# Seven destination blocks of a graph network, cut 4-4-4-4-4-3-2 instead of 4-4-4-4-3-3-3

## Chip, cores and metric

The kernel runs on one core of one Trainium2 chip. The metric is the time of one execution on the device in microseconds (us); a measurement is the median of several executions. TensorE (PE) does matrix products, VectorE (DVE) and ScalarE (ACT) elementwise work, GpSimd (POOL) helps at the start, SyncE (SP) issues transfers.

## What is computed

The reference pushes 3125 nodes with 128 features through four graph blocks over one list of 100000 edges, each closed by a residual sum and a layer norm:

```python
x = layernorm(x + gcn(x))            # one graph convolution, parametric relu
x = layernorm(x + sage(x))           # two mean-aggregating layers
x = layernorm(x + gru4(x))           # four message steps, each with a GRU cell
x = layernorm(x + gcn2(x))           # two graph convolutions, gated
# every layer holds one aggregation: agg = segment_sum(m[src], dst, 3125)
```

## The kernel before

First (to about 274 us of the span) the kernel builds a dense table of edge counts, `AT`, in 16-bit floats: 25 chunks of 125 source nodes by 3125 destination nodes. From then on an aggregation is a plain product of the features with that table. Features are held as two 16-bit parts (`pin`, a main part and a remainder), so each aggregation is 25 chunks x 2 parts of matmuls.

There are ten stages: `prep`, and then nine with an aggregation each: `gcn0`, `sage1`, `sage2`, three `gru`, `gru_last`, `gcn1`, `gcn2`. A stage goes through the 3125 destinations in seven blocks; `BLOCKS` (L43) says how many chunks of 125 destinations each block has. For a block b:

- `spmm(s, b)` (L1014, matmuls at L1029): 50 matmuls, each 125 sources x 128 features against as many columns as the block has destinations (500 for 4 chunks, 375 for 3), summed in one of two banks. It needs `parts_done` of those source blocks whose chunks it reads.
- ACT copies the sum to `AG` (L1198), which has one buffer: this waits until the dense product of the block before is done.
- `dense(s, b)` (L1034): products with the layer's weights (L1060, L1063, in the GRU stages L1052 to L1055). It waits for `AG`, and for `dense_free` or, in the GRU stages, `pre_n` of the block before, since these read the banks that it writes.
- DVE does the rest (`elem`, L739): bias, gates, layer norm (`norm`, L723), and splits the result into the two parts (`split2`, L733, L735 and L736), which ends in `parts_done`. In the GRU stages the new state is turned on TensorE in between (`turn_new`, L1067, L1078).
- In `gru_last` DVE's order for a block is: the two steps that end in `pre_n` (L804, L806), three steps to the new state (L811 to L813), then, after `turn_new`, the residual (L823), the layer norm, a scaling (L825), the split, and an update of the table's diagonal (`loops`, L698). Only then comes L804 of the next block.
- In `gcn2` DVE's order is `rest(b+1)` (L829, L836 and L837), then `elem(b)` (L797, norm up to L730); then SP stores the block (L372). The buffers alternate, so `rest(b+1)` waits until block b-1 is stored.

TensorE's order is written out by hand. In the middle of a stage it is `spmm(b+1)`, `dense(b)`, `turn_new(b-1)`. At the border of two stages the first two blocks of the next stage are started on the source chunks that are ready:

```python
sooner, early, late = START[NB - 4], START[NB - 2], START[NB - 1]   # L1092: 12, 19, 22
...
    spmm(s + 1, 0, 0, sooner)      # L1116, between spmm(s, 6) and dense(s, 6)
    dense(s, 6)
    spmm(s, 0, sooner, early)      # L1096, now in the next stage
    turn_new(s - 1, NB - 2)
    spmm(s, 1, 0, early)
    turn_new(s - 1, NB - 1)
    spmm(s, 0, early, late)
    spmm(s, 1, early, late)
    spmm(s, 0, late)               # waits for the parts of block 6
    spmm(s, 1, late)
```

In the last stage `spmm(9, 6)` is done in two halves, before and after `dense(9, 5)`.

Of the kernel before, what the change touches and what calls it, by code (L numbers as in the profile page):

```python
# [39 lines left out]
HALF = 0.5  # L40

ROUND = 12582912.0
BLOCKS = (4, 4, 4, 4, 3, 3, 3)  # L43
START = [sum(BLOCKS[:b]) for b in range(len(BLOCKS))]
NB, CPB = len(BLOCKS), max(BLOCKS)
assert sum(BLOCKS) == NC and WT * WP == NWIN and NWIN % QW == 1 and GS == 128 and WC == P
SCALE = 4096.0
# [4 lines left out]
def chunks_of(b):  # L52
    return BLOCKS[b]

# [1232 lines left out]
```

## Time and profile before

| | |
|---|---|
| median of 3 runs | 1090.76 us (1090.67 to 1091.73) |
| the profiled execution | 1091.72 us, of which 1089.9 us are its span |
| PE busy | 944.1 us, 87% of the span |
| DVE busy | 560.4 us, 51% |
| ACT busy | 301.0 us, 28% |
| granted TensorE clock, mean | 0.892 of full speed |
| the matmuls of `spmm` (L1029) | 3150, 612.3 us |

The table is built in the first quarter, in which DVE leads. From about 288 us TensorE leads, nearly without a pause. Times in rows are microseconds from the start of the span, unless marked ns.

### The profile page before, as it was taken

What the parts mean: (1) busy time and instruction counts of PE and PEld (TensorE: products, weight loads), DVE (VectorE), ACT (ScalarE), POOL (GpSimd) and SP (SyncE); (2) the same over time, 40 slices, a digit from 0 to 9 for tenths busy, and PEclk for the clock granted to TensorE, in tenths of its full rate; (3) what the DMA queues carried; (4) which work ended last, traced back from release to release, by engine and by line L of the source; (5) the groups of instructions that cost most, each with busy time, mean ns of one, the idle gap of its engine ahead of it and who ended that gap; (6) DMA issues with size and microseconds to landing.
All of it is one profiled execution on the core that took longest, in us unless ns stands there. A gap on an engine that the chain in (4) does not pass through costs nothing.

```text
span 1089.9 us, 15069 instructions
## 1 busy us (share of the span) xinstructions
PE 944.1 (87%) x5426; PEld 568.1 (52%) x5427; DVE 560.4 (51%) x1368; ACT 301.0 (28%) x412; POOL 37.0 (3%) x47
## 2 busy tenths in 40 slices
PE   5565566555599999999999999999999999899995
PEld 4455555444356556556545544554555455356453
DVE  7699989766636623256422322332333257534454
ACT  1114667999011111112122211221221234200000
POOL 2111210110000000000000000000000000000000
PEclk9566655555799999999999999999999999999998
DMA  4100000000000000000100000000000000000001
GB/s 113 39 10 9 14 14 10 9 9 0 7 24 27 22 1 2 8 19 20 36 1 1 1 15 1 1 1 15 1 1 6 26 13 24 12 1 1 17 20 31
DMA packets 21353, 15.82 MB, mean 15 GB/s; under 512 B 1522, under 2 KB 20398, under 8 KB 21302
## 3 DMA queue, kind: packets, MB, share of 16 engines
q1 hardware_dynamic: 20118, 12.49, 4.1%
q0 software_dynamic: 1184, 2.62, 0.9%
q8 instruction: 35, 0.57, 0.2%
q14 instruction: 16, 0.13, 0.0%
HBM read 10.96 MB, written 3.99 MB: 14 GB/s over the span
## 4 chain that ended last, share of the span: by engine, by line
PE 75%; DVE 10%; issue 5%; DMA 4%; ACT 4%; POOL 0%; ACTq 0%; DVEq 0%; POOLq 0%; SPq 0%
PE windows L1029 51%; PE windows L986 5%; PE windows L1052 4%; DVE arena L640 4%; PE windows L1053 4%; PE windows L1060 2%; ACT counts L1148 2%; PE windows L1054 2%; PE windows L1055 2%; DMA arena<-in_edges,arena 2%; ACT windows L1154 1%; DMA out<-arena 1%; PE bank L1078 1%; PE windows L1063 1%; PE bank L1088 1%
## 5 line engine op out<-in xcount | busy, mean ns | idle before, releaser
L1029 PE MATMUL windows<-counts,arena 125*128 125x500 f16 (+1 forms) x3150 | 612.3, 353 | 5.6 <-DVE arena L736 5.6
L1029 PEld LDWEIGHTS windows<-counts,arena 125*128 125x128 f16 x3150 | 306.4, 97 | 288.6 <-issue 10.8
L986 PE MATMUL windows<-arena 125*128 125x125 f16 x1088 | 116.7, 290 | 85.4 <-DVE arena L640 55.1
L640 DVE TENSOR_TENSOR arena<-arena 125x2000 f16<-125x2000 f16 x136 | 155.9, 1196 | 27.2 <-PE windows L986 25.3
L986 PEld LDWEIGHTS windows<-arena 125*128 125x128 f16 x1088 | 100.5, 133 | 101.0 <-DVE arena L640 83.1
L1148 ACT ACTIVATE counts<-windows 126x1000 f32 (+1 forms) x78 | 79.0, 1013 | 74.9 <-PE windows L986 74.9
L735 DVE TENSOR_SCALAR arena<-bank 125x512 f16<-125x512 f32 (+1 forms) x21 | 13.3, 634 | 156.0 <-PE bank L1078 156.0
L1198 ACT ACTIVATE arena<-windows 128x500 f32<-128x500 f32 (+1 forms) x42 | 22.6, 537 | 209.7 <-PE windows L1055 129.3
L1154 ACT ACTIVATE windows<-arena 128x1000 f32<-128x1000 f32 x76 | 76.5, 1007 | 2.4
L779 DVE TENSOR_TENSOR arena<-windows,arena 125x512 f32<-125x512 f32 (+1 forms) x14 | 8.9, 634 | 86.8 <-PE windows L1063 86.8
L1052 PE MATMUL windows<-arena 128*128 128x500 f32 (+1 forms) x112 | 51.4, 539 | 1.8 <-DVE arena L806 1.6
L1053 PE MATMUL windows<-arena 128*128 128x500 f32 (+1 forms) x112 | 51.0, 537 | 0.0
L769 DVE SCALAR_TENSOR_TENSOR arena<-windows,arena 125x128 f32<-125x128 f32 x50 | 14.2, 344 | 61.9 <-PE windows L1060 61.9
L804 DVE SCALAR_TENSOR_TENSOR arena<-windows,arena 128x500 f32<-128x500 f32 (+1 forms) x28 | 19.1, 681 | 49.3 <-ACT arena L1219 48.7
L1198 ACT ACTIVATE arena<-windows,arena 128x500 f32<-128x500 f32 (+1 forms) x21 | 13.2, 627 | 109.5 <-PE windows L1060 58.0
L1060 PE MATMUL windows<-arena 128*125 128x128 f32 x250 | 39.8, 277 | 3.4 <-DVE arena L797 3.4
L1228 ACT ACTIVATE arena<-arena 125x4 f32<-125x4 f32 (+1 forms) x28 | 8.3, 297 | 116.9 <-DVE arena L726 116.9
L1060 PEld LDWEIGHTS windows<-arena 128*125 128x125 f32 x250 | 35.7, 191 | 7.6 <-issue 4.2
L1222 ACT ACTIVATE arena<-arena 128x500 f32<-128x500 f32 (+1 forms) x28 | 18.7, 667 | 57.0 <-DVE arena L806 57.0
L413 POOL DMA_INDIRECT arena<-in_edges,arena x18 | 28.2, 1564 | 183.9 <-DVE arena L570 181.1
L1053 PEld LDWEIGHTS windows<-arena 128*128 128x128 f32 x112 | 21.2, 189 | 20.8 <-issue 14.7
L1193 ACT ACTIVATE arena<-arena 128x500 f32<-128x500 f32 (+1 forms) x14 | 8.0, 575 | 82.8 <-PE windows L1063 82.8
(250 smaller groups left out, 722.4 us busy)
## 6 DMA issues: line engine op xcount, KB each, us to landing
arena<-in_x SPq DMA_DIRECT2D x1, 1562.5 KB
arena<-in_x SPq DMA_DIRECT2D x4, 250.0 KB
x<-arena SPq DMA_DIRECT2D x4, 250.0 KB
arena<-x SPq DMA_DIRECT2D x4, 250.0 KB
out<-arena SPq DMA_DIRECT2D x4, 250.0 KB
gate_weights<-counts SPq DMA_DIRECT2D x1, 768.0 KB, 3.6
arena<-gate_weights SPq DMA_DIRECT2D x4, 192.0 KB
arena<-in_whht SPq DMA_DIRECT2D x4, 192.0 KB
```

The source lines that it names most:

```text
L413: pool.indirect_dma_start(to, None, edges_d, bass.IndirectOffsetOnAxis(ap=IDX[:, h:h + 1], axis=0)).then_inc(S["gather_in"], 16)
L640: dve.tensor_tensor(LM[:, r, :, 0:P, :], IO2.rearrange("p (a n) k -> p a n k", a=1).broadcast_to([P, SB, P, 2]), key.rearrange("p (j a k) ...
L986: pe.matmul(to[i], LM[:, r, i // 2, :, i % 2], LM[:, r, SB // 2 + i // 2, 0:WC, i % 2], start=False, stop=False, skip_group_check=True).th ...
L1029: i = pe.matmul(agg, part[:, k, :], AT[:, k, o_:o_ + m], start=k == 0 and q == 0, stop=k == NC - 1 and q == len(pin) - 1)
L1052: pe.matmul(ps[2 + g][:, 0:m], WCG[:, g * D:(g + 1) * D], AG[:, 0:m], start=True, stop=False)
L1053: pe.matmul(ps[2 + g][:, 0:m], WHH[:, g * D:(g + 1) * D], xt, start=False, stop=True)
L1054: pe.matmul(ps[4][:, 0:m], WCG[:, 2 * D:3 * D], AG[:, 0:m], start=True, stop=True)
L1055: i = pe.matmul(ps[5][:, 0:m], WHH[:, 2 * D:3 * D], xt, start=True, stop=True)
L1060: i = pe.matmul(ps[2][0:P, j * D:(j + 1) * D], AG[:, j * P:(j + 1) * P], WA, start=True, stop=True)
L1148: act.activation(ATX[:, :, bass.ds(q * (QW * W), QW * W)].rearrange("p c (m d) -> p c m d", d=W), eight(half)[0:P + 1].rearrange("p m (d c ...
L1154: act.activation(eight(half), ZR.rearrange("p (a b) -> p a b", a=1).broadcast_to([128, QW, WC]), ACT.Copy).then_inc(S["zeroed"], 1)
L1198: act.activation(AG[:, 0:m], agg, ACT.Copy, scale=scale).then_inc(S["ag_ready"], 1)
```

## The change

One line. The seven blocks have 4, 4, 4, 4, 4, 3 and 2 chunks instead of 4, 4, 4, 4, 3, 3 and 3. All that is derived from `BLOCKS` follows: block 4 goes from 375 to 500 columns, block 5 stays at 375, block 6 goes from 375 to 250; `early` goes from 19 to 20 and `late` from 22 to 23, `sooner` stays 12. The number of blocks, and of instructions that are made once a block, is the same.

```diff
-BLOCKS = (4, 4, 4, 4, 3, 3, 3)
+BLOCKS = (4, 4, 4, 4, 4, 3, 2)
```

## Rows read from the trace of the kernel before

**Rows 1.** Busy time of each engine by stretch: PE, PEld, DVE, ACT, POOL, clock, DMA.

```profile
288.00:400.00 112.00, 111.87 (x612) 61.81 (x613) 60.62 (x192) 12.14 (x26) 0.00 (x0) 0.98 0.06 18
...
545.00:851.00 306.00, 306.00 (x1390) 161.40 (x1389) 93.26 (x147) 61.17 (x106) 0.00 (x0) 1.00 0.02 5
851.00:955.00 104.00, 98.94 (x451) 51.21 (x450) 57.94 (x171) 34.64 (x48) 0.00 (x0) 0.98 0.05 15
955.00:1050.00 95.00, 95.00 (x522) 51.85 (x521) 40.28 (x127) 5.83 (x11) 0.00 (x0) 1.00 0.03 8
1050.00:1090.00 40.00, 28.43 (x181) 18.41 (x179) 20.34 (x85) 3.88 (x9) 0.00 (x0) 0.88 0.10 28
```

**Rows 2.** Groups of instructions by form: count, busy us, mean ns of one, idle before.

```profile
L1029 PE MATMUL windows<-counts,arena 125*128 125x500 f16 x1800 | 392.1, 376 | 5.6 <-DVE arena L736 5.6
L1029 PEld LDWEIGHTS windows<-counts,arena 125*128 125x128 f16 x3150 | 306.4, 97 | 288.6 <-issue 10.8 <-DVE arena L736 3.1
L1029 PE MATMUL windows<-counts,arena 125*128 125x375 f16 x1350 | 220.2, 323 | 0.0
```

**Rows 3.** Timeline of `prep`: start, us, engine, line, operation [idle before, releaser].

```profile
293.88 0.75 DVE L736 SCALAR_TENSOR_TENSOR arena<-arena 125x512 f16<-125x512 f32 x1
...
295.84 0.62 DVE L736 SCALAR_TENSOR_TENSOR arena<-arena 125x384 f16<-125x384 f32 x1
...
296.51 14.19 PEld L1029 LDWEIGHTS windows<-counts,arena 125*128 125x128 f16 x68 [0.19 <-DVE arena L736]
```

**Rows 4.** Timeline of `gru_last` and the border behind it, TensorE.

```profile
896.99 0.60 PE L1078 MATMUL bank<-arena 128*125 128x128 f32 x4
897.43 8.15 PE L1029 MATMUL windows<-counts,arena 125*128 125x375 f16 x50
905.66 0.87 PE L1052 MATMUL windows<-arena 128*128 128x375 f32 x2
909.51 0.60 PE L1078 MATMUL bank<-arena 128*125 128x128 f32 x4
...
917.94 0.82 PE L1052 MATMUL windows<-arena 128*128 128x375 f32 x2
...
921.75 0.49 PE L1078 MATMUL bank<-arena 128*125 128x128 f32 x3
...
928.90 0.87 PE L1052 MATMUL windows<-arena 128*128 128x375 f32 x2 [1.59 <-DVE arena L806]
...
935.72 0.49 PE L1078 MATMUL bank<-arena 128*125 128x128 f32 x3
...
945.12 0.59 PE L1078 MATMUL bank<-arena 128*125 128x128 f32 x3 [0.86 <-DVE arena L813]
...
945.55 2.70 PE L1029 MATMUL windows<-counts,arena 125*128 125x500 f16 x12
...
950.69 4.27 PE L1029 MATMUL windows<-counts,arena 125*128 125x500 f16 x12 [2.44 <-DVE arena L736]
```

**Rows 5.** The clock there, by stretch, columns as in the first group.

```profile
951.00:952.00 1.00, 1.00 (x4) 0.39 (x3) 0.09 (x1) 0.00 (x0) 0.00 (x0) 0.50 0.18 52
```

**Rows 6.** Timeline of the end of `gcn2`, TensorE and DVE.

```profile
1039.15 1.13 DVE L797 SCALAR_TENSOR_TENSOR arena<-windows,arena 125x128 f32<-125x128 f32 x4 [1.12 <-PE windows L1060]
...
1050.60 1.13 DVE L797 SCALAR_TENSOR_TENSOR arena<-windows,arena 125x128 f32<-125x128 f32 x4 [0.98 <-PE windows L1060]
...
1060.54 1.13 DVE L797 SCALAR_TENSOR_TENSOR arena<-windows,arena 125x128 f32<-125x128 f32 x4
...
1069.14 0.56 DVE L836 TENSOR_TENSOR arena<-arena 125x384 f32<-125x384 f16 x1 [4.39 <-DMA out<-arena]
...
1077.56 0.56 DVE L836 TENSOR_TENSOR arena<-arena 125x384 f32<-125x384 f16 x1 [3.48 <-DMA out<-arena]
...
1079.07 0.87 DVE L797 SCALAR_TENSOR_TENSOR arena<-windows,arena 125x128 f32<-125x128 f32 x3
...
1082.54 0.87 DVE L797 SCALAR_TENSOR_TENSOR arena<-windows,arena 125x128 f32<-125x128 f32 x3
```

## Prediction

> **What bounds the kernel now.** First the busy time by stretch [rows 1]. From 288 us on TensorE is the bound: it is busy for 306.00 of 306 us in the plain GRU stages and for 95.00 of 95 us in the stretch after 955. It pauses in two places only: `gru_last`, 851 to 955 us, with 98.94 of 104 us, and the end of `gcn2`, 1050 to 1090 us, with 28.43 of 40. So a change that leaves TensorE's work alone can win or lose only there, and at the very start, where the stretch from 288 us still lacks 0.13 us.
>
> Second, what one matmul costs [rows 2, 4]. 50 matmuls of 375 columns take 8.15 us from the first start to the last end; less the 0.323 us of one, over 49 steps, that is 159.7 ns from start to start. 12 of 500 columns take 2.70 us, which by the same sum is 211 ns. 125 columns more cost 51 to 52 ns, so 250 columns should cost 108 ns, an estimate from these two rows.
>
> Third, the timeline of `gru_last` [rows 4]. A `turn_new(b-1)` starts at 896.99 and the `dense` after it at 905.66, and in between TensorE has one 375-column `spmm`. The row's bracket names what it waits for in the later case: L806, the end of `pre_n`. That is DVE's long chain for a block: residual, norm, scaling, split, diagonal, and only then the gate steps of the next block. From one start to the other I call it the chain, and read its length by the chunks of (the block that is finished, the block whose gates follow):
> - (4, 4): 896.99 to 905.66, 8.67 us.
> - (4, 3): 909.51 to 917.94, 8.43 us.
> - (3, 3): 921.75 to 928.90, 7.15 us.
>
> So a chunk less in the finished block saves 1.28 us, and a chunk less in the next gates 0.24 us. What covers the chain is the `spmm` in between, and it is cover that the new sizes move.
>
> Fourth, the clock. After the pause of 2.44 us at 950.69 the next 12 matmuls take 4.27 us, where 12 before it took 2.70 [rows 4]; the granted clock is 0.50 there, the lower of the two levels, 1.2 GHz [rows 5]. That costs 1.57 us. After the pause of 1.59 us at 928.90 no such thing is seen.
>
> **The change part by part.**
>
> *TensorE's work: nothing.* Columns are 3125 as before, and cost goes by a fixed part for each matmul and a part for each column; both counts stay (350 matmuls in a stage). Bounds: below, no gain, as there are as many instructions; above, a 250-column matmul could be held up by its weight load, which has 97 ns on average [rows 2] against 108. I take 0 and keep the rest as a rival.
>
> *`prep`: +0.4 us.* TensorE has caught up with DVE at block 4: its load at 296.51 waits for L736 of that block, which ends at 296.46 [rows 3]. The block before ended at 294.63, so three chunks took 1.83 us; a fourth costs at most a third of that, 0.6, and at least the three instructions' growth, about 0.3. I take 0.4. Then nothing waits any more.
>
> *The plain stages: nothing.* Their cover for block 5 falls from 50 x 160 = 8.0 to 50 x 108 = 5.4 us. In the plain GRU stages, 306 us without a pause [rows 1], the chain is only split and gates: the residual, the norm, the scaling and the diagonal, most of its steps, are not in it. If that cover did not suffice, each 0.1 us of it would cost 0.3 us over three stages. In `gcn0` I find the new state of block 4 about as late as TensorE gets to it; bounds 0 and 0.3, I take 0.1.
>
> *`gru_last`, pause by pause*, start to start, with 0.43 us for four transposes (897.43 less 896.99) and 0.33 for three:
> - `dense(3)` and `dense(4)` now each wait 8.67 - 0.43 - 7.99 = 0.25. The first is then covered by a 500-column `spmm` (10.57): -0.25.
> - `dense(5)` waits for the (4, 3) chain, now under the 375-column `spmm(6)`: 8.43 - 0.43 - 7.99 = 0. After, block 4 has four chunks: the chain is (4, 4), and `spmm(6)` takes 5.40: 8.67 - 0.43 - 5.40 = 2.84. So +2.84.
> - `dense(6)` is covered by 24 matmuls of 500 columns, 5.07, in both. The chain is (3, 3) now, and 7.15 - 0.33 - 5.07 = 1.75 is the pause; then it is (4, 3): 8.43 - 0.43 - 5.07 = 2.93. So +1.18.
> - `turn_new(6)`: from 935.72 to 945.12 is 9.40 us, against 0.33 and 38 matmuls, 8.04: a pause of 1.03. After, block 6 has a chunk less in its two gate steps (0.24) and in four more steps of that kind, so about 8.7, against 0.33 and 40 matmuls, 8.46: none. So -1.03.
> - The first matmul that needs block 6: 945.12 to 950.69 is 5.57, against 0.43 and 2.54: 2.60. After, 5.57 less 1.28 for a chunk, against 0.22 and 2.54: 1.53. So -1.07.
>
> Together +1.67. What is behind that last pause shrinks from 12 matmuls to 8, so the copy of the first sum is late by about 0.2: +1.9. To this comes the clock. The stretch at 0.50 behind the last pause should go with the pause, which falls below the 1.59 us after which none is seen: -1.57. But the two pauses before `dense(5)` and `dense(6)` are 2.84 and 2.93 us, longer than the 2.44 that brought the clock down. Bounds: nothing, and 1.57 each, 3.1. The nearest row is the one of 2.44, so I take more than half: 2.3. The stage: 1.9 - 1.57 + 2.3 = +2.6, between +0.3 and +3.4.
>
> On this the Trainium skill has a rule, page "TensorE: Matmul & The Clock Gate", section "What's actually happening": the clock is low by default, activity releases it, and the check runs free, not from the kernel's start. The row agrees with the first part; no row here shows the second. By the rows alone both pauses would cost their 1.57 us in every execution, and the stage +3.4; by the rule each would cost it in some executions and not in others.
>
> *The end of `gcn2`: +1.1 us.* Up to the block that starts at 1050.60 DVE follows TensorE, one 500-column block each 11.45 us (1039.15 to 1050.60). From there a ring leads: `rest(b+1)` waits for the store of block b-1, `elem(b)` comes behind it, and its store holds the next `rest` [rows 6].
> - Block 3's L797 starts at 1060.54 now, held by the ring. After, TensorE's block 4 has 500 columns, so it is 1050.60 + 11.45 = 1062.05: +1.51.
> - `elem(4)` and its store get a fourth chunk. The store of four chunks leaves an idle time of 4.39 before L836, that of three 3.48: +0.9. Three chunks of `elem` take 3.47 (1079.07 to 1082.54), four about 4.2, as L797 alone grows by 0.26 and three steps like it follow: +0.75.
> - `rest(6)` takes 1.51 for three chunks (1077.56 to 1079.07): -0.4 for one less. `elem(6)`: -0.75. Its store: -0.9, if a store of two chunks goes on along the same line; -0 if it does not.
>
> Sum 1.51 + 0.9 + 0.75 - 0.4 - 0.75 - 0.9 = +1.1, bounds +0.7 and +2.0. What is late next is only the end.
>
> **The sum.** 0.4 + 0.1 + 2.6 + 1.1 = +4.2 on the profiled execution, 1091.72 us: 1095.9. That execution is the longest of the runs shown, 0.96 above their median, and as its stretch at the lower clock need not occur in the others, I take half of that off: 1095.4. Bounds of the parts: 0.3 + 0 + 0.3 + 0.7 = 1.3, and 0.6 + 0.3 + 3.4 + 2.0 = 6.3, so 1092.0 to 1098.0.
>
> **Rivals.** 0.2%, 2.2 us, is about what a measurement of this kernel can tell from no change.
>
> *The pauses come, the clock stays up.* Without the 2.3 us the sum is +1.9: about 1093.2. For it: each pause alone is not much longer than 1.59. Against: 2.44 was enough.
>
> *The turn-round is set by the last block alone: faster.* If `dense(5)` and `dense(6)` did not come to wait, because DVE has the gates ahead of the norm, a smaller last block would save the pauses at the border (1.03, 1.07, 1.57) and a chunk of `elem`, `rest` and store at the end (2.05): with +0.5 at the start, 1086.5. It decides if the chain of `dense(5)` is under 5.83 us. Against it: the bracket at 928.90 names L806, and the chain is 8.4 to 8.7 in three places.
>
> *The weight load paces the 250-column matmuls.* There are 450. At 120 ns instead of 108 they cost 5.4 us more, 1100.8; it decides from about 113 ns. For it: 97 ns of load is close to 108. Against: loads stay hidden at 160.
>
> *No net change.* The plain stages gain a little and the ring absorbs it: 1091. For it: the whole sum is four small numbers of both signs.
>
> **Chances.** Pauses with the clock 0.58; pauses without it 0.16; faster turn-round 0.07; weight load 0.08; no net change 0.11. The range 1091.8 to 1098.0 takes in the first two whole and a part of the no-change case, and leaves out some 0.2. Slower by over 0.2% (above 1092.9): 0.58 + 0.08 + most of the second, 0.11 = 0.77. Within: 0.05 + 0.11 = 0.16. Faster: 0.07.
>
> **What would show it.** Right: idle before L1052 <- L806 of about 2.8 us twice, none before `turn_new(6)`, a granted clock of 0.5 behind one or both, and less than 2 us before the first matmul of block 6; at the end L797 of block 3 released by TensorE and a longer ring. Wrong: `dense(5)` starting right behind `spmm(6)`; 50 matmuls of 250 columns over 6 us; an idle time in the plain GRU stages.

## The result, and the profile after

The changed kernel takes 1099.61 us (1098.93 to 1099.76), the kernel before 1091.24 us beside it: a ratio of 1.0074, with a 95% interval of 1.0057 to 1.0092. It is slower by 8.4 us. The direction was forecast, the size was not: 1095.4 was the forecast and 1098.0 the end of the range.

The profiled execution took 1099.62 us, with a span of 1097.8 us, 7.9 more than before. Busy time by stretch in the changed kernel (columns as in [rows 1]):

```profile
288.00:400.00 112.00, 111.99 (x607) 60.95 (x606) 59.98 (x190) 11.94 (x25) 0.00 (x0) 0.98 0.06 18
...
545.00:851.00 306.00, 306.00 (x1390) 160.77 (x1389) 93.28 (x147) 61.74 (x107) 0.00 (x0) 1.00 0.02 5
851.00:955.00 104.00, 98.59 (x439) 51.97 (x438) 55.54 (x162) 33.75 (x46) 0.00 (x0) 0.97 0.05 14
955.00:1050.00 95.00, 92.03 (x502) 49.70 (x501) 40.82 (x132) 6.72 (x13) 0.00 (x0) 1.00 0.03 7
```

The plain stages are as full as before [rows 1]. New idle time lies around 955 us: the stretch behind it, full before, lacks 2.97 us. The matmuls of `spmm` by form:

```profile
L1029 PE MATMUL windows<-counts,arena 125*128 125x500 f16 x2250 | 487.7, 375 | 4.6 <-DVE arena L736 4.6
L1029 PE MATMUL windows<-counts,arena 125*128 125x375 f16 x450 | 73.3, 323 | 0.0
L1029 PE MATMUL windows<-counts,arena 125*128 125x250 f16 x450 | 49.9, 270 | 0.0
```

Their sum is 610.9 us, 612.3 before [rows 2]: the work did not grow. Where the span grew is read from the chain that ended last, by the starts that it lists for TensorE's groups of 50 `spmm` matmuls, each stretch in both kernels:

| stretch | before | after | difference |
|---|---|---|---|
| start of the span to the first `spmm` matmul | 288.13 | 287.75 | -0.38 |
| to the first group of 50 in `gcn0` | 23.92 | 24.66 | +0.74 |
| to the first group of 50 in `gru_last`, six borders of stages | 539.68 | 540.64 | +0.96 |
| to the first group of 50 in `gcn1` | 104.10 | 109.05 | +4.95 |
| to L797 of block 2 in `gcn2`, one border | 94.77 | 95.09 | +0.32 |
| to the end of the span | 39.30 | 40.61 | +1.31 |

The first row is ahead of all that the change touches: in the traces of all kernels here the first `spmm` matmul starts between 287.32 and 288.70 us. In the second row +0.48 lies in the first 100 matmuls (23.53 us for 23.05), and behind the first of them none waits in the changed kernel. What is longer is the half clock at their start: by the mean clock of these five us, 0.63 before and 0.57 after, it ends at 291.7 and 292.3, so it lasts 3.6 and 4.6 us. The first line is of the kernel before, the others are of the changed one:

```profile
288.00:293.00 5.00, 4.87 (x15) 1.91 (x16) 4.77 (x15) 0.00 (x0) 0.00 (x0) 0.63 0.01 2
...
288.00:293.00 5.00, 5.00 (x15) 1.85 (x14) 4.75 (x16) 0.00 (x0) 0.00 (x0) 0.57 0.01 2
...
287.75 23.53 PE L1029 MATMUL windows<-counts,arena 125*128 125x500 f16 x100 [3.20 <-DVE arena L736]
```

The fourth row holds most. Its timeline in the changed kernel, TensorE:

```profile
914.32 0.60 PE L1078 MATMUL bank<-arena 128*125 128x128 f32 x4
914.75 5.53 PE L1029 MATMUL windows<-counts,arena 125*128 125x250 f16 x50
...
922.95 0.87 PE L1052 MATMUL windows<-arena 128*128 128x375 f32 x2 [2.66 <-DVE arena L806]
...
928.50 0.60 PE L1078 MATMUL bank<-arena 128*125 128x128 f32 x4
...
936.87 0.66 PE L1052 MATMUL windows<-arena 128*128 128x250 f32 x2 [2.69 <-DVE arena L806]
...
953.56 2.70 PE L1029 MATMUL windows<-counts,arena 125*128 125x500 f16 x12
...
957.64 1.86 PE L1029 MATMUL windows<-counts,arena 125*128 125x500 f16 x8 [1.39 <-DVE arena L736]
957.66 0.36 SPq L346 DMA_DIRECT2D arena<-in_w  x1
...
958.06 0.33 SPq L347 DMA_DIRECT2D arena<-in_b  x1
958.75 0.59 ACT L1198 ACTIVATE arena<-windows 128x500 f32<-128x500 f32 x1 [3.38 <-PE windows L1029]
960.96 1.14 PE L1060 MATMUL windows<-arena 128*125 128x128 f32 x8 [1.45 <-DMA arena<-in_b]
```

Against [rows 4]: 50 matmuls of 250 columns take 5.53 us, (5.53 - 0.27) / 49 = 107.3 ns each. The pause before `dense(6)` grows from 1.59 to 2.69 us, and one of 2.66 is new before `dense(5)`. Behind both the clock is down, by stretch:

```profile
923.00:927.00 4.00, 4.00 (x8) 2.30 (x9) 2.03 (x3) 1.72 (x2) 0.00 (x0) 0.60 0.02 4
937.00:941.00 4.00, 4.00 (x12) 3.31 (x13) 1.65 (x3) 1.53 (x2) 0.00 (x0) 0.57 0.00 0
```

`dense(5)` takes 5.55 us (922.95 to 928.50), where 375 columns took 3.81 in [rows 4] (917.94 to 921.75): 1.74 us of half clock. `dense(6)` takes 4.29 us to the next `spmm` at 941.16, where at full clock it takes 2.54 in the plain GRU stages: about as much. The pause before `turn_new(6)` is gone, the last one is 1.39. And a wait is there that the kernel before does not show: `dense(0)` of `gcn1` waits 1.45 us for that stage's weights, issued at 957.66, when the last block's parts are done.

At a border of two plain GRU stages the difference is small and recurs. In the kernel before:

```profile
644.58 0.59 ACT L1198 ACTIVATE arena<-windows 128x500 f32<-128x500 f32 x1 [6.78 <-PE windows L1029]
645.60 1.00 PE L1052 MATMUL windows<-arena 128*128 128x500 f32 x2
```

and in the changed one:

```profile
645.88 0.59 ACT L1198 ACTIVATE arena<-windows 128x500 f32<-128x500 f32 x1 [7.53 <-PE windows L1029]
646.57 1.08 PE L1052 MATMUL windows<-arena 128*128 128x500 f32 x2
```

The copy of block 0's sum ends at 645.17 there, 0.43 ahead of the product that needs it; here it ends at 646.47 and the product starts 0.10 behind it. The busy column does not show so small a wait: TensorE reads 306.00 of 306 us in both kernels.

The end of `gcn2` in the changed kernel, DVE and one row of TensorE:

```profile
1057.19 1.12 DVE L797 SCALAR_TENSOR_TENSOR arena<-windows,arena 125x128 f32<-125x128 f32 x4 [0.94 <-PE windows L1060]
...
1068.64 1.13 DVE L797 SCALAR_TENSOR_TENSOR arena<-windows,arena 125x128 f32<-125x128 f32 x4 [1.15 <-PE windows L1060]
...
1077.25 0.56 DVE L836 TENSOR_TENSOR arena<-arena 125x384 f32<-125x384 f16 x1 [4.39 <-DMA out<-arena]
...
1087.21 0.42 DVE L836 TENSOR_TENSOR arena<-arena 125x256 f32<-125x256 f16 x1 [4.24 <-DMA out<-arena]
...
1089.44 1.19 PE L1060 MATMUL windows<-arena 128*125 128x128 f32 x4 [5.62 <-DVE arena L797]
```

L797 of block 3 is released by TensorE now, where the ring held it [rows 6]; and `rest(6)` waits 4.24 us for the store of four chunks, where three took 3.48.

### The profile page after: what moved, and what is told of

Read it like the earlier page. It is cut to its first block, busy times and chain, and to the rows that moved or that the text cites. A ratio compares the mean times of both kernels' runs of the same rounds, so it can differ in the third digit from the quotient of the medians.

```text
span 1097.8 us, 15069 instructions
## 1 busy us (share of the span) xinstructions
PE 948.4 (86%) x5426; PEld 569.9 (52%) x5427; DVE 560.2 (51%) x1368; ACT 301.2 (27%) x412; POOL 36.8 (3%) x47
## 4 chain that ended last, share of the span: by engine, by line
PE 76%; DVE 9%; issue 5%; DMA 4%; ACT 4%; ACTq 1%; POOL 0%; DVEq 0%; POOLq 0%; SPq 0%
PE windows L1029 52%; PE windows L986 5%; PE windows L1052 4%; PE windows L1053 4%; DVE arena L640 4%; PE windows L1060 2%; ACT counts L1148 2%; PE windows L1054 2%; PE windows L1055 2%; DMA arena<-in_edges,arena 2%; ACT windows L1154 1%; PE bank L1078 1%; PE windows L1063 1%; DMA out<-arena 1%; PE bank L1088 1%
## 5 line engine op out<-in xcount | busy, mean ns | idle before, releaser
L1029 PE MATMUL windows<-counts,arena 125*128 125x500 f16 (+2 forms) x3150 | 611.0, 353 | 4.6 <-DVE arena L736 4.6
L735 DVE TENSOR_SCALAR arena<-bank 125x512 f16<-125x512 f32 (+2 forms) x21 | 13.3, 635 | 157.7 <-PE bank L1078 157.7
L1198 ACT ACTIVATE arena<-windows 128x500 f32<-128x500 f32 (+2 forms) x42 | 22.6, 537 | 210.0 <-PE windows L1055 129.3
L1052 PE MATMUL windows<-arena 128*128 128x500 f32 (+2 forms) x112 | 52.8, 553 | 5.4 <-DVE arena L806 5.4
L1053 PE MATMUL windows<-arena 128*128 128x500 f32 (+2 forms) x112 | 53.0, 557 | 0.0
L779 DVE TENSOR_TENSOR arena<-windows,arena 125x512 f32<-125x512 f32 (+2 forms) x14 | 8.9, 634 | 86.2 <-PE windows L1063 86.1
L1060 PE MATMUL windows<-arena 128*125 128x128 f32 x250 | 40.0, 277 | 7.4 <-DVE arena L797 5.8
L804 DVE SCALAR_TENSOR_TENSOR arena<-windows,arena 128x500 f32<-128x500 f32 (+2 forms) x28 | 19.1, 682 | 49.2 <-ACT arena L1219 48.5
L1198 ACT ACTIVATE arena<-windows,arena 128x500 f32<-128x500 f32 (+2 forms) x21 | 13.2, 627 | 111.8 <-PE windows L1060 61.0
L1228 ACT ACTIVATE arena<-arena 125x4 f32<-125x4 f32 (+2 forms) x28 | 8.3, 297 | 123.3 <-DVE arena L726 123.3
L1060 PEld LDWEIGHTS windows<-arena 128*125 128x125 f32 x250 | 35.0, 190 | 13.0 <-issue 8.1
L1222 ACT ACTIVATE arena<-arena 128x500 f32<-128x500 f32 (+2 forms) x28 | 18.7, 667 | 60.2 <-DVE arena L806 60.2
L1053 PEld LDWEIGHTS windows<-arena 128*128 128x128 f32 x112 | 21.9, 196 | 21.2 <-issue 19.0
L1052 PEld LDWEIGHTS windows<-arena 128*128 128x128 f32 x112 | 21.0, 195 | 21.0 <-issue 16.6
```

Of the source, the lines that this page charges most:

```text
L1029: i = pe.matmul(agg, part[:, k, :], AT[:, k, o_:o_ + m], start=k == 0 and q == 0, stop=k == NC - 1 and q == len(pin) - 1)
L1052: pe.matmul(ps[2 + g][:, 0:m], WCG[:, g * D:(g + 1) * D], AG[:, 0:m], start=True, stop=False)
L1053: pe.matmul(ps[2 + g][:, 0:m], WHH[:, g * D:(g + 1) * D], xt, start=False, stop=True)
L1060: i = pe.matmul(ps[2][0:P, j * D:(j + 1) * D], AG[:, j * P:(j + 1) * P], WA, start=True, stop=True)
L1198: act.activation(AG[:, 0:m], agg, ACT.Copy, scale=scale).then_inc(S["ag_ready"], 1)
```

## The experiments

Each kernel is compared with runs of the kernel before on the same chip. The changed kernel is 1.0074 of it. The median of the kernel before is 1091.24 us beside the changed kernel and 1091.70 to 1092.09 beside the experiments, so a difference of medians from 1099.61 is good to about 1 us. A second figure is therefore given from the traces, "from `gcn0` on": the time from the first group of 50 in `gcn0`, by its start in the timeline, to the end of the span, 785.52 us in the changed kernel and 778.02 in the kernel before. It leaves out a start that differs from execution to execution.

**Gate steps ahead of the split.** The chain in `gru_last` is cut by 1.5 us, by order alone.

```diff
+            def gate_steps(s, b):      # L804 to L806 as they were
...
-                    wait("r_ready", val("r_ready", s, b))
...
+                    if kind == "gru" or b == 0:
+                        gate_steps(s, b)
...
                          "u_ready")
+                        if b + 1 < NB:
+                            gate_steps(s, b + 1)
                         split2(y, cs, pout)
```

> The changed kernel, with one thing moved: in gru_last DVE does the two gate steps of the next block (L804, L806) before the split and the diagonal of the block that it finishes, instead of behind them. The changed kernel takes 1099.6 us against 1091.2 before, and its trace has pauses of 2.66 and 2.69 us before dense(5) and dense(6) of gru_last, each with some 3.4 us at half clock behind it that cost 1.74 us. Theory A (DVE's chain is too long for the short cover, and the clock falls because of the pause): the chain loses 1.5 us, both pauses fall to about 1.2, the clock stays up, so 2 x 1.5 + 2 x 1.74 = 6.5 us less: 1093.1. Rival B (the gates come late because ACT's table load and sigmoids are late, DVE's split is only in front of them by chance): the pauses shrink by less than 0.5 us, and the time stays above 1097.5.

Measured: 1092.6 us, ratio 1.0008 (0.9998 to 1.0017). TensorE at the two places (L1060 is the first line of the gated product here, L745 the end of `pre_n`):

```profile
920.61 0.87 PE L1060 MATMUL windows<-arena 128*128 128x375 f32 x2 [1.25 <-DVE arena L745]
...
924.47 0.60 PE L1086 MATMUL bank<-arena 128*125 128x128 f32 x4
...
931.33 0.66 PE L1060 MATMUL windows<-arena 128*128 128x250 f32 x2 [1.18 <-DVE arena L745]
```

The pauses are 1.25 and 1.18 us, `dense(5)` takes 3.86 (920.61 to 924.47), and the clock is 1.00 throughout. Theory A is borne out, and with it the size: 7.0 us by medians and 6.64 from `gcn0` on, for an edit that shortens a chain by 1.5.

The same edit on the kernel before:

> The kernel before, with the gate steps ahead of the split and the diagonal in gru_last. Its trace has pauses there of 0.25, 0.25 and 1.6 us before dense products. Theory A (a chain shorter by 1.5 us): these go, 2.0 us less, about 1089.8; the gain of the same edit on the changed kernel was 7.1. Rival B (the edit helps by something else, the same in both): 5 us and more, below 1087.

Measured: 1089.53 us, ratio 0.9978 (0.9968 to 0.9988), 2.2 us less. Its trace still has 0.8 us of the pause of 1.59, so that one does not go whole; from `gcn0` on it is 2.45 less, of which some 0.56 belongs to a clock that did not fall behind the last pause here (theory J below). The edit is worth three times as much on the new blocks, so most of what it takes away there is what the new blocks had brought.

**The pauses filled.** To part the pause from the clock behind it.

```diff
+                    if STAGES[s][0] == "gru_last" and b >= NB - 2:
+                        for _ in range(12):
+                            pe.matmul(ps[7][:, 0:500], STAGES[s][1][0][:, 0, :], AT[:, 0, 1000:1500],
+                                      start=True, stop=True)
                     dense(s, b)
```

> The changed kernel, with 12 more matmuls of 500 columns on TensorE before dense(5) and again before dense(6) of gru_last; they write a bank that nobody reads there, so they only fill the two pauses (12 x 0.211 = 2.54 us against 2.66 and 2.69). Theory A (the clock falls because TensorE pauses): the granted clock stays 1.00 through both dense products, the waits for DVE stay where they are in time, 2 x 1.74 = 3.5 us less: 1096.1. Rival C (the clock falls for another reason, for instance because of the shapes of the matmuls that follow): no change, 1099.6, or more if the fillers run into the work behind them.

Measured: 1096.78 us, ratio 1.0046 (1.0029 to 1.0062), 2.8 us under the changed kernel by medians. In its profile the clock stays up:

```profile
922.00:928.00 6.00, 5.87 (x24) 3.37 (x23) 3.19 (x6) 2.00 (x2) 0.00 (x0) 1.00 0.00 0
```

and the two `dense` products shrink: from the `spmm` of block 5 to the matmuls behind `dense(6)` the chain takes 36.76 us, 40.14 in the changed kernel, 3.38 less. The clock falls because TensorE pauses; and that part alone is 3.4 of the 8 us. From `gcn0` on the trace is 3.25 us shorter; the median, 2.8, also holds the start, which differs by execution.

**Weights early.** One wait of SP is left out for `gcn1`, whose weights lie where only TensorE had read.

```diff
-                    if v:
+                    if v and kind != "gcn1":
                         sp.wait_ge(S["parts_done"], v)
```

> The changed kernel, with one wait less on SP: the weights of gcn1 are loaded when the last dense product of gru_last has read the old ones, and not only when the last block's parts are done as well. In the changed kernel dense(0) of gcn1 waits 1.45 us for that load. Theory D (with 8 matmuls instead of 12 behind the last parts the load is no longer covered): that wait goes, what stays is the copy of the first sum, 0.1 us: 1.4 us less, 1098.2. Rival E (dense(0) would wait as long for the copy of the sum or for TensorE's own work): no change, 1099.6.

Measured: 1097.13 us, ratio 1.0044 (1.0027 to 1.006), in runs of 1095.9, 1096.0, 1098.3 and 1098.4. The spread is larger than the effect, so the timeline has to say it:

```profile
957.89 1.86 PE L1029 MATMUL windows<-counts,arena 125*128 125x500 f16 x8 [1.38 <-DVE arena L736]
958.99 0.59 ACT L1198 ACTIVATE arena<-windows 128x500 f32<-128x500 f32 x1 [3.37 <-PE windows L1029]
959.68 1.11 PE L1060 MATMUL windows<-arena 128*125 128x128 f32 x8
```

From the first of the 8 matmuls to `dense(0)` it is 1.79 us, 3.32 in the changed kernel: 1.53 less, and the product now follows the copy. Theory D holds, and from `gcn0` on this trace is 1.60 us shorter. It is one of the two slower runs, and the clock falls behind both pauses in it. The two faster runs have no trace: why they are 2.4 us faster is not shown.

**The last cut at chunk 22.**

```diff
-            sooner, early, late = START[NB - 4], START[NB - 2], START[NB - 1]
+            sooner, early, late = START[NB - 4], START[NB - 2], START[NB - 1] - 1
```

> The changed kernel, with the last cut at the borders of stages at source chunk 22 instead of 23, so that 6 matmuls instead of 4 follow the end of block 0's sum and cover its copy on ACT. In the changed kernel TensorE starts dense(0) about 0.17 us late at each of some eight borders (5.20 instead of 5.03 us from the end of the last matmul to the next product of 50 in a plain GRU stage). Theory F (that lateness is the copy of the first sum, without cover): about 0.15 us less at seven borders, 1.1 us in all, and nothing at the border behind gru_last, where what is won behind the last wait is lost before it: 1098.5. Rival G (the lateness comes from a weight load or from the larger blocks themselves): no change, 1099.6.

Measured: 1096.83 us, ratio 1.0047 (1.003 to 1.0063). That is 2.8 us less, more than expected, and the trace parts it: from the first `spmm` matmul to the first group of 50 in `gru_last` the chain takes 564.08 us, 565.30 in the changed kernel, 1.2 less, and across the border of `gcn1` and `gcn2` 94.73 for 95.09, so the cut gains 1.6. The rest is the clock, which in this profiled execution fell behind one pause only:

```profile
921.95 0.87 PE L1052 MATMUL windows<-arena 128*128 128x375 f32 x2 [2.66 <-DVE arena L806]
...
934.17 1.17 PE L1052 MATMUL windows<-arena 128*128 128x250 f32 x2 [2.69 <-DVE arena L806]
```

The pauses are the same to 0.01 us, but `dense(5)` takes 3.85 us here (921.95 to 925.80). Theory F holds, for 1.6 us instead of 1.1. The other 1.7 of this execution is a fall that did not come, and nothing shows that the cut kept it away; the other three runs have no trace.

**A third output buffer in `gcn2`**, on the changed kernel and on the one before.

```diff
-                u, t = U2[b % 2][:, 0:m, :], T[:, 0:m, :]
-                if b >= 2:
-                    wait(f"out_stored{b % 2}", val(f"out_stored{b % 2}", s, b - 2))
+                u, t = U3[b % 3][:, 0:m, :], T[:, 0:m, :]
+                if b >= 3:
+                    wait(f"out_stored{b % 3}", val(f"out_stored{b % 3}", s, b - 3))
...
+        U3 = U2 + [RX]
```

> The changed kernel, with three output buffers in gcn2 instead of two, so that rest(b+1) waits for the store of block b-2 and no longer of block b-1. In the changed kernel the last 40.6 us (from L797 of block 2) are 1.3 longer than in the kernel before. Theory H (the ring of rest, elem and store leads the end): the waits of L836 go, DVE follows TensorE, and by the rows of the changed kernel the last store ends some 35.2 us behind the start of the block with 500 columns at 1056.9 instead of 40.9: 5.7 us less, 1093.9. Rival I (TensorE or the last store sets the end, the ring only fills the time): less than 1 us gained, above 1098.5.

Measured: 1094.04 us, ratio 1.0014 (1.0005 to 1.0024).

> The kernel before, with the same third output buffer. Theory H: the ring leads there as well from 1050.6 us on; without it the last store ends some 35.9 us behind 1050.3 instead of 39.6: 3.7 us less, 1088. Compared with the changed kernel's 35.2 the small last block is then the shorter end by 0.7 us, where with the ring it is the longer one by 1.3. Rival I: no change, 1091.5.

Measured: 1087.1 us, ratio 0.9956 (0.994 to 0.9973). From `gcn0` on the traces are 5.33 and 4.58 us shorter than those of the changed kernel and the kernel before (some 0.5 of the second is the clock, shown below). The first step of `rest` (L836, L837 in these two) waits in neither. From L797 of block 2 to the end it is now 35.0 us with the new blocks (1057.67 to 1092.7) and 35.2 with the old (1049.19 to 1084.4), where with the ring it was 40.6 and 39.3. The ring led the end in both, and it is what made the smaller last block the longer end; without it the difference is 0.2 us the other way, not the 0.7 expected.

The profiled execution of the second one shows something else as well, at the border behind `gru_last`:

```profile
949.74 2.71 PE L1030 MATMUL windows<-counts,arena 125*128 125x500 f16 x12 [2.43 <-DVE arena L737]
...
953.28 1.14 PE L1061 MATMUL windows<-arena 128*125 128x128 f32 x8 [0.84 <-DMA arena<-in_b]
```

The pause is 2.43 us, 2.44 in [rows 4], but the clock does not fall: 12 matmuls take 2.71 us instead of 4.27. So `dense(0)` comes to the weights early and waits 0.84. From the first matmul behind the pause to `dense(0)` it is 3.54 us with the full clock and 4.10 with the half one.

**The last pause of the kernel before, filled**, to see that on purpose.

```diff
+                if last_gru:
+                    for _ in range(11):
+                        pe.matmul(ps[7][:, 0:500], STAGES[s - 1][1][0][:, 0, :], AT[:, 0, 1000:1500],
+                                  start=True, stop=True)
                 spmm(s, 0, late)
```

> The kernel before, with 11 more matmuls of 500 columns on TensorE in the pause of 2.44 us before the first matmul that needs block 6 of gru_last; they write a bank that nobody reads there. The profiled execution before had the clock down behind that pause (12 matmuls in 4.27 us), an execution with the third buffer had the same pause, 12 in 2.71 us, and a wait of 0.84 us for gcn1's weights. Theory J (the half clock hides the weight load, so it costs only 4.10 - 3.54 = 0.56 us net): the clock stays up, the wait of 0.8 us for the load shows, 0.6 us less than the executions with the fall: 1091.0 to 1091.6 in all runs. Rival K (the fall costs its whole 1.57 us, as the prediction has it): no wait for the load, 1090.2 to 1090.7.

Measured: 1091.49 us, ratio 0.9996 (0.9987 to 1.0006), ten runs from 1090.15 to 1092.25. Its profile:

```profile
951.34 2.71 PE L1029 MATMUL windows<-counts,arena 125*128 125x500 f16 x12
...
954.90 1.14 PE L1060 MATMUL windows<-arena 128*125 128x128 f32 x8 [0.85 <-DMA arena<-in_b]
```

The mechanism of theory J is there, 3.56 us and a wait for the weights. The median lies where J puts it, but 0.2 us from the kernel before and within the interval of no change, and the runs spread by 2.1 us where J wanted all within 0.6, although this pause cannot drop the clock any more. Most of such a spread can come from ahead of the edit: in the five traces of the old blocks the first group of 50 in `gcn0` starts 311.00 to 312.63 us into the span. From there on, this execution takes 777.49 us for 778.02, 0.53 less, as J has it for one execution each; rival K's 1.57 is out.

**Everything together**: the four edits on the new blocks; the same without the cut on the old.

> The blocks 4-4-4-4-4-3-2 with all four edits: the gate steps ahead of the split in gru_last, gcn1's weights early, the last cut at chunk 22, three output buffers. If the causes add up (7.1 measured for the gates, some 1.4 for the weights, 1.1 for the cut, 5.7 for the buffers): 1084.3. If they cover each other, what one takes away comes back as another wait: above 1087.

Measured: 1084.29 us, ratio 0.9928 (0.9912 to 0.9945).

> The blocks 4-4-4-4-3-3-3 with the gate steps ahead of the split in gru_last, gcn1's weights early and three output buffers. By the trace of the kernel before the gates take the pauses of 0.25, 0.25 and 1.6 us away (2 us), the weights nothing, the buffers 3.7: 1086. Theory (the change lost by the covers it shortened, and not by itself): the kernel with the new blocks and all edits is at or below this one. Rival (smaller blocks cost by themselves): this one is faster by 2 us and more.

Measured: 1085.01 us, ratio 0.9934 (0.9917 to 0.9951). The first is 15.3 us under the changed kernel by medians and 14.61 from `gcn0` on. The causes add up there: 6.64 for the gates, 1.60 for the weights, 1.27 for the cut (its 1.6 less the part ahead of that stretch, and without the clock) and 5.33 for the buffers make 14.84. With the covers repaired, the two block lists are equal within what was measured (770.91 and 770.33 us from `gcn0` on), and both kernels are faster than the kernel before and the changed one.

## Why the prediction was wrong

The mechanism was right: the cover of DVE's chain shrinks in `gru_last`, the clock falls behind the pauses, and the ring makes the end longer. Two steps of the sum failed. One is in the part on `gru_last`, the -1.57 us for the stretch at 0.50 that should go with the last pause: that stretch had covered a weight load, and without it 1.45 us of waiting for the load stand in its place. The other is the premise that the change can win or lose only where TensorE is seen to pause, so that the plain stages get 0.1: the copy of the sum cost 1.54 us over the start and the borders. And one term was too small, the clock, with 2.3 for 3.5.

- *TensorE's work: nothing.* Right: 107.3 ns for 108.
- *`prep`: +0.4.* The number came out by luck. The +0.48 of the first 100 matmuls is the longer half clock behind their start (4.6 us for 3.6, so half of 1 us), which differs by execution: 2.95 to 5.80 us in the twelve traces. In the changed kernel's profile no matmul waits for `prep`'s block 4, and in the kernel before the load's 0.19 us in [rows 3] held up none. The wait that was meant does exist. It shows where the half clock is short, 3.2 us, as in the run with the gates first:

```profile
296.11 5.25 PE L1037 MATMUL windows<-counts,arena 125*128 125x500 f16 x24 [0.33 <-DVE arena L736]
```

- *The plain stages: nothing.* Wrong by about 0.16 us a border. The pauses that were looked for are not there. But the sum's copy, which the prediction charged once, with 0.2 behind `gru_last`, has lost its cover at every border of stages: 0.96 us over six, 0.32 between `gcn1` and `gcn2`, and 0.26 in `gcn0` (the rest of the +0.74). The cut at chunk 22 gave 1.6 back.
- *The pauses in `gru_last`.* Right to 0.1 us. The traces list 2.66, 2.69, none and 1.39 where 2.84, 2.93, none and 1.53 were forecast, but the prediction reckons its pauses 0.16 longer than a trace lists them: it has 1.75, 1.03 and 2.60 for pauses of 1.59, 0.86 and 2.44.
- *The clock.* The step that took 2.3 of 3.1 us. Both pauses cost 1.74 in the profiled execution, 3.5 together and above the bound of 1.57 each that [rows 4] gave. Pauses of 2.43 and 2.44 us stand in the traces with and without a fall, and so do pauses of 2.66 us. The rule of the Trainium skill (page "TensorE: Matmul & The Clock Gate", section "What's actually happening") is that the check runs free; these rows agree with it. The four runs of the changed kernel lie within 0.83 us, which speaks for both falls in all of them, but only one has a trace.
- *The stretch at half clock behind the last pause: -1.57.* Wrong in kind. It was counted as saved. In the kernel before it had covered a weight load, which waits for the last block's parts, so the half clock costs 0.56 us net there and not 1.57. With 8 matmuls behind that pause instead of 12 the load stands bare, 1.45 us. The prediction has no word on this load: it looked at what TensorE waits for before, not at what would be late next, on SP's queue, once TensorE is sooner there. It also took one execution for the rule: of the four traces of the old blocks that have this pause, the clock falls in one.
- *The end of `gcn2`: +1.1.* Right, +1.31, cause shown by the third buffer.
- *The half of 0.96 us taken off* for the profiled execution's place among its runs does not show: the result lies 8.4 above the median, and the spans differ by 7.9.

Counted up, the forecast of +4.2 lacks 3.7 of the 7.9 by which the spans differ. The clock has 1.2 of that, the weights 1.45, the copy 1.2, the end 0.2 and the first 100 matmuls 0.1; the start of the span takes 0.4 off and the pauses 0.1. Of the rivals, the weight load that paces the matmuls, the faster turn-round and no net change are out. A pause without the clock was seen once, behind one of the two pauses in the run with the cut at chunk 22; elsewhere only where these two were filled or cut short.

## What to carry to other kernels

A smaller last block shortens the work behind a wait, and every cover that hung on that work with it: for each stretch that shrinks, list all that runs beside it (copies, chains on other engines, loads on a queue), at every place where the pattern recurs, before a gain is booked. A stretch that is slow may be hiding something; what it covers has to be found before its cost is counted as saved. And where a ring or a chain sets the pace, look at its order and its buffers first: here a few lines there were worth 7.0 and 5.6 us on the new blocks, and once they were in, the choice of blocks was worth nothing that the runs can tell.

## What was not expected of the hardware

Equal pauses of TensorE lower its clock in some executions and not in others: the two of 2.66 to 2.70 us did so seven times out of eight in four traces of the new blocks, the one of 2.43 or 2.44 once in four of the old, where the 12 matmuls behind it take 4.27 or 2.71 us. A store's time went on along the line of its size: DVE waits 4.24 us for four chunks and 3.48 for three; from the end of DVE's last step to the end of the span it is 3.75 us for three chunks (1086.15, kernel before) and 3.0 for two (1094.79, changed kernel). The two loads of `gcn1`, 64 and 62.5 KB, take 3.3 us from issue (957.66) to the matmul that they release (960.96), about as long as the store of three chunks with 187.5 KB.
